# Moving the weight-magnitude pass of a BitNet-style layer from a stage of its own into the attention stages

## The edit

The stage `pabs` goes. Its sums are taken inside `plat` (20 slabs in 36 iterations) and `ploc` (76 slabs in 132 iterations): GpSimd (POOL) issues the loads, now of 512 KB each (rows of 512 B for two matrices, of 4 KB for the third), into two buffers in the scratch area, and ACT takes one slab at the head of an iteration, in front of its wait for the maximum. The magnitudes that ACT writes beside the sum are now bf16. The chain that makes the scales, and the 32 small products `gsc`, `usc` that ended `pa2`, move to the head of `prout`, where the first matmul waits for the scales.

```diff
-    run_phase("pabs", [
-        (blk.sync, pabs_pre), (blk.sync, pabs_sync),
-        (blk.scalar, pabs_scalar), (blk.vector, pabs_vec),
-        (blk.tensor, pabs_tensor),
-    ])
...
+    absb = AT("absb", [128, 2, 1024], F32, TR0 + 4096)
+    absd = AT("absd", [128, 2, 1024], BF16, TR0)
...
+    def abs_src(sl):
...
+        mat, k = divmod(sl, 32)
+        if mat == 0:
+            return wg3[:, :, 128 * k:128 * k + 128]
+        if mat == 1:
+            return wu3[:, :, 128 * k:128 * k + 128]
+        return wd3[:, k:k + 1, :]
+
+    def mk_abs_gens(phname, nit, sl0, sl1):
+        nsl = sl1 - sl0
+
+        def slabs_for(it):
+            return range(sl0 + (nsl * it) // nit, sl0 + (nsl * (it + 1)) // nit)
+
+        def gp_gen(e, ck, w):
+            ck("a0")
+            for it in range(nit):
+                for sl in slabs_for(it):
+                    if sl - 2 >= sl0:
+                        w(e, "abs_%d" % (sl - 2), cS)
+                    src = abs_src(sl)
+                    dAp[sl % 2].tag(e.dma_start(
+                        out=absb[:, sl % 2, :].rearrange(
+                            "p (a n) -> p a n", a=src.shape[1]),
+                        in_=src), 16)
+
+        def s_abs(e, it, base, ck, w):
+            for sl in slabs_for(it):
+                if base is not None and not isinstance(e, _StubEng):
+                    c = dAp[sl % 2]
+                    e.wait_ge(c.h, base[c.name] + 16 * ((sl - sl0) // 2 + 1))
+                cS.tag(e.activation(out=absd[:, sl % 2, :],
+                                    in_=absb[:, sl % 2, :], func=AFT.Abs,
+                                    accum_out=absS[:, sl:sl + 1]))
+                ck("abs_%d" % sl)
+        return gp_gen, s_abs, slabs_for
...
-    def ploc_scalar(e, ck, w):
+    def ploc_scalar(e, ck, w, hook=lambda it: None):
         nit = 8 * NT
         for it in range(nit + 4):
+            hook(it)
             if it < nit:
...
+    plat_gp_abs, plat_s_abs, _plat_slabs = mk_abs_gens("plat", 2 * NT + 4, 0, 20)
...
+    ploc_gp_abs, ploc_s_abs, _ploc_slabs = mk_abs_gens("ploc", 8 * NT + 4, 20, 96)
...
     run_phase("ploc", [
-        (blk.vector, ploc_vec), (blk.scalar, ploc_scalar),
+        (blk.gpsimd, ploc_gp_abs),
+        (blk.vector, ploc_vec), (blk.scalar, ploc_scalar_wrapped),
         (blk.tensor, ploc_tensor),
     ])
...
     def prout_vec(e, ck, w):
+        e.reduce_sum(stt[:, 8:9], absS[:, 0:32], axis=AX.X)
...
+        ck("wsc_fin")
+        e.wait_ge(cV.h, nw)
+        for tt in range(NT):
...
     def prout_tensor(e, ck, w):
...
+            if g == 0:
+                w(e, "wsc_fin", cV)
```

More of the change, by code:

```diff
@@ L148, in build_nc @@
     wsc = AT("wsc", [128, 8], F32)
-    absS = AT("absS", [128, 48], F32)
+    absS = AT("absS", [128, 96], F32)
     stt = AT("stt", [128, 16], F32)
@@ L183, in build_nc @@
     sqd = AT("sqd", [128, 2, D], F32, Q0 + 24576)
-    absb = AT("absb", [128, 2, 2048], F32, Q0)
-    absd = AT("absd", [128, 2, 2048], F32, Q0 + 16384)
     outw_b = AT("outw_b", [128, 8, D], BF16, V0)
@@ L235, in build_nc @@
     dWp = [Ctr(es, nc, "dWa"), Ctr(es, nc, "dWb")]
+    dAp = [Ctr(es, nc, "dAa"), Ctr(es, nc, "dAb")]
     dS, dSb = dSp
@@ L242, in build_nc @@
     cG = Ctr(es, nc, "cG")
-    ALLC = dSp + dGp + dWp + [cV, cS, cT, cG]
+    ALLC = dSp + dGp + dWp + dAp + [cV, cS, cT, cG]
     blk = es.enter_context(nc.Block())
@@ L407, in build_nc @@
-    dbg_dump([("dbg_wsc", wsc[:, :])])
     if PHLIM < 2:
@@ L650, in pa2_vec @@
             ck("v_rq_%d" % oc)
[L651 to L658, removed]
     def pa2_tensor(e, ck, w):
@@ L829, in build_nc @@
         return nc
+    NSLAB = 96
+    def abs_src(sl):
+        wg3 = wgT.rearrange("(c p) n -> p c n", p=128)
+        wu3 = wuT.rearrange("(c p) n -> p c n", p=128)
+        wd3 = wdT.rearrange("(c p) n -> p c n", p=128)
+        mat, k = divmod(sl, 32)
[29 more added lines that the diff above has]
+        return gp_gen, s_abs, slabs_for
     def plat_vec(e, ck, w):
@@ L885, in plat_vec, with plat_scalar @@
                 ck("v_pt_%d" % p2)
-    def plat_scalar(e, ck, w):
+    def plat_scalar(e, ck, w, hook=lambda it: None):
         nit = 2 * NT
         for it in range(nit + 4):
+            hook(it)
             if it < nit:
@@ L959, in plat_tensor, with plat_scalar_wrapped, hook @@
                 emit_sc(e, it + 1)
+    plat_gp_abs, plat_s_abs, _plat_slabs = mk_abs_gens("plat", 2 * NT + 4, 0, 20)
+    def plat_scalar_wrapped(e, ck, w):
+        base = CK.get(("plat", "a0"))
+        it2 = [0]
+        def hook(it):
+            plat_s_abs(e, it, base, ck, w)
+        plat_scalar(e, ck, w, hook)
     run_phase("plat", [
-        (blk.vector, plat_vec), (blk.scalar, plat_scalar),
+        (blk.gpsimd, plat_gp_abs),
+        (blk.vector, plat_vec), (blk.scalar, plat_scalar_wrapped),
         (blk.tensor, plat_tensor),
@@ L1103, in ploc_tensor, with ploc_scalar_wrapped, hook @@
                 emit_sc(e, it + 1)
+    ploc_gp_abs, ploc_s_abs, _ploc_slabs = mk_abs_gens("ploc", 8 * NT + 4, 20, 96)
+    def ploc_scalar_wrapped(e, ck, w):
+        base = CK.get(("ploc", "a0"))
+        def hook(it):
+            ploc_s_abs(e, it, base, ck, w)
+        ploc_scalar(e, ck, w, hook)
     run_phase("ploc", [
-        (blk.vector, ploc_vec), (blk.scalar, ploc_scalar),
+        (blk.gpsimd, ploc_gp_abs),
+        (blk.vector, ploc_vec), (blk.scalar, ploc_scalar_wrapped),
         (blk.tensor, ploc_tensor),
@@ L1120, in prout_vec @@
     def prout_vec(e, ck, w):
+        e.reduce_sum(stt[:, 8:9], absS[:, 0:32], axis=AX.X)
+        e.reduce_sum(stt[:, 9:10], absS[:, 32:64], axis=AX.X)
+        cV.tag(e.reduce_sum(stt[:, 10:11], absS[:, 64:96], axis=AX.X))
+        ck("asums")
+        w(e, "wsc_mm1", cT)
+        cV.tag(e.tensor_copy(srcp[0:1, 0:3], pb[0][0:1, 0:3]))
+        ck("wsc_row")
+        w(e, "wsc_mm2", cT)
+        e.tensor_scalar(out=wsc[:, 3:6], in0=pb[0][:, 0:3],
+                        scalar1=1.0 / (D * INNER), scalar2=1e-5,
+                        op0=Alu.mult, op1=Alu.max)
+        e.drain()
+        e.reciprocal(out=wsc[:, 0:1], in_=wsc[:, 3:4])
+        e.reciprocal(out=wsc[:, 1:2], in_=wsc[:, 4:5])
+        nw = cV.tag(e.reciprocal(out=wsc[:, 2:3], in_=wsc[:, 5:6]))
+        ck("wsc_fin")
+        e.wait_ge(cV.h, nw)
+        for tt in range(NT):
+            e.tensor_scalar(out=gsc[:, tt:tt + 1], in0=sxr[:, tt:tt + 1],
+                            scalar1=wsc[:, 3:4], scalar2=None, op0=Alu.mult)
+            inst = e.tensor_scalar(out=usc[:, tt:tt + 1], in0=sxr[:, tt:tt + 1],
+                                   scalar1=wsc[:, 4:5], scalar2=None,
+                                   op0=Alu.mult)
+            if tt == NT - 1:
+                cV.tag(inst)
+        ck("scales")
         for g in range(32):
@@ L1130, in prout_tensor @@
     def prout_tensor(e, ck, w):
+        w(e, "asums", cV)
+        cT.tag(e.matmul(pb[0][0:1, 0:3], onesf[:, 0:1], stt[:, 8:11],
+                        start=True, stop=True))
+        ck("wsc_mm1")
+        w(e, "wsc_row", cV)
+        cT.tag(e.matmul(pb[0][:, 0:3], onesf[0:1, 1:129], srcp[0:1, 0:3],
+                        start=True, stop=True))
+        ck("wsc_mm2")
         rw = routw_b[:, :, :].rearrange("p a n -> p (a n)")
```

## The program it belongs to

```python
def _weight_quant(w):
    scale = 1.0 / jnp.clip(jnp.mean(jnp.abs(w)), 1e-05)
    wq = jnp.clip(jnp.round(w * scale), -1.0, 1.0) / scale
    return w + jax.lax.stop_gradient(wq - w)
...
gate = jax.nn.silu(_bitlinear(x, w_gate))      # 1024 -> 4096
up = _bitlinear(x, w_up)                       # 1024 -> 4096
return _bitlinear(gate * up, w_down)           # 4096 -> 1024
...
x = x + attention(xn) + ffn(xn)
```

## Where the time went without the edit

| what | value |
|---|---|
| time, median of 2 runs | 2587.79 us (2585.2 to 2590.39) |
| the profiled execution's own time | 2588.49 us |
| its span, slowest core (core 3) | 2587.0 us |
| spans of the 8 cores | 2562.7 to 2587.0 us |
| busy PE / DVE / ACT | 1343.7 / 1258.0 / 646.4 us |
| stage `pabs` on core 3 | about 16.96 to 240.21 us |
| stage `plat` | about 747 to 829 us |
| stage `ploc` | about 829 to 1317 us |

### Profiler output for the unedited kernel

One profiled execution on the slowest core, in us unless ns is written; L12 is line 12 of the kernel. 1 busy time (PEld: TensorE's weight loads), 2 busy tenths in 40 slices (PEclk: granted clock), 3 DMA queues, 4 the chain that ended last, 5 costly groups with the idle time before them and its releaser, 6 DMA issues.

```text
span 2587.0 us, 24707 instructions; the slowest of 8 cores (2562.7 to 2587.0 us)
## 1 busy us (share of the span) xinstructions
PE 1343.7 (52%) x6982; PEld 678.2 (26%) x6982; DVE 1258.0 (49%) x2757; ACT 646.4 (25%) x1403; POOL 87.4 (3%) x109
## 2 busy tenths in 40 slices
PE   0000111159963333333356646999999206766765
PEld 0000000024651222222220232444444003333332
DVE  0001777634456666666666244555554444334333
ACT  2444222200014333333312003323332331111111
POOL 0000000001000000000000000100100000000000
PEclk9999999989975555555565767999999658887788
DMA  7775222323300000000000345434522462433331
GB/s 185 227 230 200 73 73 81 91 28 37 42 9 1 1 1 1 1 1 1 1 8 1 114 133 202 150 134 147 177 100 82 154 198 96 157 128 114 138 147 73
DMA packets 116867, 241.62 MB, mean 93 GB/s; under 512 B 26496, under 2 KB 64512, under 8 KB 114688
## 3 DMA queue, kind: packets, MB, share of 16 engines
q1 hardware_dynamic: 76912, 175.03, 20.7%
q0 software_dynamic: 39824, 65.02, 9.1%
HBM read 195.99 MB, written 54.53 MB: 97 GB/s over the span
## 4 chain that ended last, share of the span: by engine, by line
PE 39%; DVE 19%; DMA 18%; issue 13%; ACT 7%; DVEq 3%; SPq 1%; ACTq 0%; POOL 0%; POOLq 0%
PE pb L1453 9%; PE pb L1459 9%; DMA xres<-x_own 7%; PE pb L1079 3%; DMA absb<-wgT 2%; PE pb L814 2%; PE pb L794 2%; PE pb L777 2%; PE pb L1063 2%; DMA absb<-wuT 2%; ACT tq_sb L1612 2%; PE pb L1094 2%; DMA wdf<-wdT 2%; ACT absd L369 2%; DMA absb<-wdT 2%
## 5 line engine op out<-in xcount | busy, mean ns | idle before, releaser
L1453 PE MATMUL pb<-wgq,XQ 128*128 128x512 bf16 x1024 | 389.4, 380 | 29.3 <-DVE wuq L1403 29.3
L1459 PE MATMUL pb<-wuq,XQ 128*128 128x512 bf16 x1024 | 389.4, 380 | 0.0
L1639 PE MATMUL pb<-wdq,xh_fm 128*128 128x512 bf16 x512 | 207.4, 405 | 31.6 <-DVE xh_fm L1578 29.7
L1079 PE MATMUL pb<-identb,pe_sb 128*128 128x128 bf16 x512 | 74.7, 299 | 286.6 <-DVE pe_sb L1013 286.6
L1641 PE MATMUL pb<-wdq,xh_fm 128*128 128x512 bf16 x512 | 206.9, 404 | 0.0
L1432 DVE SCALAR_TENSOR_TENSOR hwb<-pb,usc,sg_sb 128x512 f32<-128x512 f32 x128 | 96.0, 750 | 190.6 <-ACT sg_sb L1350 190.6
L1628 PE MATMUL pb<-identb,xh_tm 128*128 128x128 bf16 x512 | 59.7, 298 | 221.8 <-DVE xh_tm L1571 220.3
L1350 ACT ACTIVATE sg_sb<-pb,gsc 128x512 f32<-128x512 f32 x128 | 88.2, 689 | 312.8 <-PE pb L1453 307.5
L1612 ACT ACTIVATE tq_sb<-hrb,sh_t 128x4096 f32<-128x4096 f32 x16 | 59.4, 3711 | 358.0 <-DVE dsc_t L1563 358.0
L1019 DVE CAST pt_sb<-pb 128x512 bf16<-128x512 f32 x128 | 88.5, 692 | 120.4 <-PE pb L1079 120.4
L1453 PEld LDWEIGHTS pb<-wgq,XQ 128*128 128x128 bf16 x1024 | 100.4, 98 | 153.0 <-issue 34.7
(11 more groups left out here) (198 smaller groups left out, 2487.8 us busy)
## 6 DMA issues: line engine op xcount, KB each, us to landing
h_scr<-hwb POOLq DMA_DIRECT2D x32, 1024.0 KB, 5.5
hrb<-h_scr SPq DMA_DIRECT2D x16, 2048.0 KB, 8.9
absb<-wgT SPq DMA_DIRECT2D x16, 1024.0 KB, 7.1
absb<-wuT SPq DMA_DIRECT2D x16, 1024.0 KB, 6.9
absb<-wdT SPq DMA_DIRECT2D x16, 1024.0 KB, 5.8
wq<-wgT SPq DMA_DIRECT2D x8, 2048.0 KB, 9.4
wq<-wuT SPq DMA_DIRECT2D x8, 2048.0 KB, 10.2
wdf<-wdT SPq DMA_DIRECT2D x32, 512.0 KB, 4.2
```

Of the source, the lines that this page charges most:

```text
L1079: inst = e.matmul(pb[3 * (p2 % 2) + 1][:, 128 * q4:128 * q4 + 128], pe_sb[:, p2 % 4, 128 * q4:128 * q4 + 128], identb[:, :], start=True, s ...
L1453: inst = e.matmul(bg[:, :], XQ[:, kk, 128 * tt:128 * tt + 128], wgq[:, nt % 2, kk, :], start=(kk == 0), stop=(kk == 7))
L1459: inst = e.matmul(bu[:, :], XQ[:, kk, 128 * tt:128 * tt + 128], wuq[:, nt % 2, kk, :], start=(kk == 0), stop=(kk == 7))
L1639: e.matmul(bd0[:, :], xh_fm[:, kk, :], wdq2[:, kk, 0:512], start=(kk == 0), stop=(kk == 31))
```

## Expected

The prediction took the magnitude stage as bound by loads and the attention stages by a ring of DVE and PE work. It summed 2588 - 223 + 3 + 5 + 4 = 2377 us and predicted 2378 us, range 2362 to 2408.

## On the chip

The kernel now needs 7.2% less time.

The changed kernel took 2414.53 us (median of 11 runs, 2386.95 to 2424.67) where the kernel before took 2588.93 us (median of 10). The ratio is 0.928 with a 95% interval of 0.9233 to 0.9326: faster. It leaves the run at 2424.67 us out, and so it is not the quotient of the two medians (0.933).

The account below looks back on a forecast made before the run.

Parts of the forecast that it names:

- Removed: 223 us: Magnitude stage ahead of the layer norm: load-bound, ended by a barrier, wholly on the path, so its removal saves 223 us.
- The sums fit into ScalarE's gap: Local attention: ACT idles 2.3 us an iteration before the maximum; at most one slab of 1.2 us comes in each.
- I allow 5 us for the first loads and the tails: Slab loads in the attention stages: about 10 us available per load with two buffers; 5 us added for starts and ends.
- I allow 3 us: Latent attention: ACT's 1.0 us gap is a little under a slab, 20 of 36 iterations have one; 3 us added.
- 4 us for the scale chain: Head of the latent projection: the chain making the scales now holds up the projection, adding 4 us.
- the 32 small products only move: The small products moved to the projection's head were given no cost of their own.
- The rival that the loads come too late: Attention stages: 96 loads of 11.4 us in series, 528 us more, about 2900 us in all; slower had chance 0.01.
- The rival of function tables: Attention stages: ACT swaps tables between magnitude and exponential, using up the gap; gain under 2%; within 2% had chance 0.03.

## Afterwards

### Why the prediction was right, and which term was off

- **Outcome: right.** The forecast was 2378 us in a range of 2362 to 2408, faster by over 2%. The ratio is 0.928. Five of the eleven runs took 2387 to 2389 us, 10 us above the forecast; the median of all eleven, 2414.53 us, lies 6.5 us above the range, for which the prediction has no term. The main cause is the removal of a stage that ended in a barrier and in which only DMA and ScalarE worked: on the mean of the eight cores the layer norm starts 212.2 us earlier (228.3 to 16.1 us). With that stage put back ahead, its result unused, the head grew by 213.3 us and the mean span by 207.7 us.
- **"Removed: 223 us": mis-sized.** The 223.25 us were the stage on core 3. It was the slowest core before because its first stage ended last (the layer norm started at 240.2 us there, at 221.7 to 235.2 us on the other seven). Core 3 itself lost 208.1 us (2587.0 to 2378.9), within 3 us of the 211 us that the prediction had summed, but another core now ends last (2389.2 us), its down matmul stage 472.3 us long where the eight cores' mean is 466.3. What the cores lose on the mean is 212 us in this stage, and what the kernel lost in these profiles is 198 us. The error of this term and that of the terms below (12 us allowed, about 19 us measured) go the same way, and it is the width of the range that holds both.
- **The sums fit into ScalarE's gap: right.** A slab was put at 1.2 us and took 1.06 + 0.19 us. With loads and sums left out of the attention, the local stage took 491.3 us, with them 498.2 us, with every slab summed twice 495.1 us. So another 95 us of ScalarE work cost the iterations of that stage nothing; behind the last of them it cost 2.8 us (core 3: 13.63 us, against 10.81 us in a run with single sums whose loads SyncE issued and in which VectorE's multiplies were as fast). With single sums ScalarE's wait for the row maximum fell from 292.5 to 213.7 us, and that took up most of their 95 us.
- **"I allow 5 us for the first loads and the tails": another cost had no term.** The tail that this term names is in the next point. The local stage grew by 7.6 us, and 5.8 us of it were neither first loads nor tails. GpSimd spends 0.88 us on issuing a load of 512 B rows, and VectorE's bf16 multiplies, 277 and 280 ns long before, took 0.63 and 0.51 us where they fell into it; they lie on the chain of VectorE and TensorE work that sets the length of an iteration, which went from 3.68 to 3.91 us there. With the loads issued by SyncE, and nothing else changed, the multiplies took 277 and 280 ns and the stage 492.4 us. The Trainium skill ("SBUF — State Buffer", section "SBUF: two separate sides") says that VectorE in its two-port modes and GpSimd share a port pair that is locked, not split: who starts first has it for the whole instruction and the other waits. The trace does not say in which mode these multiplies ran. It agrees on the order: issue first, multiply held; with two sums in front the issue came behind the multiplies, and they were not held. It does not show "the whole instruction": the first multiply of the iteration shown ended 0.03 us after the issue (633.75 against 633.72 us) though it takes 0.28 us by itself, and an issue of 0.53 us that began 0.28 us ahead of a multiply did not lengthen it.
- **"I allow 3 us" for sums that do not fit into the latent stage's gap: 4.8 us, and of another kind.** The sums fitted: the last exponential of that stage starts as early with them as without (74.4 and 74.5 us into the stage). What grew is its end. The last slab's load had not landed, ScalarE stood still for it (2.9 us on the mean of the eight cores) and then summed it, so that the stage's last write by ScalarE came 4.3 us later (79.1 to 83.4 us into the stage); and GpSimd's first issue for the local stage held a copy of VectorE, 1.12 instead of 0.69 us. With SyncE's loads the stage took 84.5 instead of 86.5 us: the last slab's sum began 1.5 us earlier (80.4 instead of 81.9 us) and the copy took 0.69 us again.
- **4 us for the scale chain, where "the 32 small products only move": 4.7 us, with 2.4 us back.** On the mean of the eight cores the first matmul of the projection comes 2.5 us later in its stage (5.8 to 8.3 us). VectorE writes its first result 5.2 us later (6.9 to 12.1 us), since it now makes the 32 products first, in 4.0 us. The pooled latents, where these had stood, became 2.4 us shorter.
- **The rival that the loads come too late: no.** They landed in 3.8 to 4.5 us (median), and on core 2 ScalarE stood still before them for 5.5 us in all, 2.3 of them before the last slab of the latent stage. **The rival of function tables: no.** There were 7 table loads, none at the sums.

### What to carry to other kernels

A stage that keeps only DMA and one engine busy is worth moving into stages where that engine waits; check by the idle time before its next instruction, in one iteration, whether a piece fits, and cut the pieces to that size. Leave the last iterations of a stage free of pieces whose load cannot land in time: one such slab made the latent stage 4.3 us longer here. Look next at who issues the loads: on GpSimd an issue of many short rows held up VectorE work on the critical ring here, on SyncE it did not. Take the length of a removed stage from all cores, not from the slowest one, which may be slowest because of that stage.

### What was not expected of the hardware

- Summing every slab twice on ScalarE made the local stage shorter, 498.2 to 495.1 us, because it moved GpSimd's issue 1.2 us later, off VectorE's multiplies.
- The issue took GpSimd 0.88 us for 512 KB in rows of 512 B and 0.53 us in rows of 4 KB, SyncE 0.37 and 0.33 us.
- The layer norm stage took 270.5 us behind the old stage (270.3 us when it was put back) and 272.3 us without it. Without it all cores start the layer norm within 1.6 us of each other, with it within 18.5 and 10.8 us; whether that is the reason was not tried.
